# A gated cross-attention and feed-forward block: staging places for weights, and the order of the first loads and splits

## The diff under test

- The raw weight pieces get 8 places: two over the buffer of x of batch 2, six in a buffer of their own. The buffer of x of batch 1 no longer holds one.
- The third and fourth transposed pieces of batch 1 land in places of their own (over weight places 5 to 7) and their parts go where those of batch 0 went (`first_x`, `first_c`), so S of batch 1 can be computed whole before the transposes of batch 0. All four are loaded ahead of the weights.
- SyncE starts with Wz and Wt, which ScalarE issued before. x of batch 1 is loaded after five weight pieces and ctx of batch 1, and waits for no weight piece.
- Splits: both low parts of ctx of batch 0 are made by GpSimd, and the low parts of pieces 0 to 3 too (of these VectorE made one low part of ctx and pieces 1 and 3 before). VectorE's splits of pieces 4, 6, 12 and 8 and `sum_inputs(1)` stand at other points of its program.
- TensorE computes the second half of S of batch 1 before the transposes of batch 0, and the first feed-forward chunk of rows 0 to 127 between the second and third transposes. It waits for each weight piece at its first use.
- `att_prod` goes to its PSUM bank in place, and the compiler's scratch for DMA descriptors is set to 1024.

```diff
-    PLACES = 4
+    PLACES = 8
...
-        xb_all = sb("xb", [P, 2 * T * D + max(T * D, 3 * PLACE)])
-        xb = [xb_all[:, n * T * D:(n + 1) * T * D].rearrange("p (t d) -> p t d", t=T) for n in range(3)]
-        place = [xb_all[:, 2 * T * D + n * PLACE:2 * T * D + (n + 1) * PLACE] for n in range(3)]
-        place.append(xb_all[:, 2 * T * D - PLACE:2 * T * D])
+        xb = [sb(f"xb{n}", [P, T, D]) for n in range(3)]
+        w_raw = sb("w_raw", [P, (PLACES - 2) * PLACE])
+        xb_flat = xb[2][:, :, :].rearrange("p t d -> p (t d)")
+        place = [xb_flat[:, n * PLACE:(n + 1) * PLACE] for n in range(2)]
+        place += [w_raw[:, n * PLACE:(n + 1) * PLACE] for n in range(PLACES - 2)]
...
+        second_raw = [w_raw[:, 3 * PLACE + n * KH * C:3 * PLACE + (n + 1) * KH * C]
+                      .rearrange("p (k c) -> p k c", k=KH) for n in range(2)]
...
                 if b == 1:
                     sp.wait_ge(m_done, 1)
                     sp.wait_ge(wp_ready, 1)
-                    sp.wait_ge(w_split[3], 1)
...
+                elif p >= 5:
+                    for j in (2, 3):
+                        sp.wait_ge(t_lo_of(1, j), t_lo_count(1, j))
...
+            sp.dma_start(wz_raw, wz_t).then_inc(wt_wz_loaded, 16)
+            sp.dma_start(wt_raw, wt.rearrange("(t p) c -> p t c", p=P)).then_inc(wt_wz_loaded, 16)
...
-            load_t(1, 0)
-            load_t(1, 1)
-            for n in W_ORDER[0:4]:
+            for j in range(4):
+                load_t(1, j)
+            for n in W_ORDER[0:5]:
                 load_w(n)
             for t in range(T):
                 load_c(1, t)
-            load_t(1, 2)
-            load_t(1, 3)
-            for n in W_ORDER[4:7]:
-                load_w(n)
             for t in range(T):
                 load_x(1, t)
-            for n in W_ORDER[7:10]:
+            for n in W_ORDER[5:10]:
                 load_w(n)
...
+            c_low(0, 0)
             c_low(0, 1)
             rstd_x(0)
             t_low(1, 0)
+            t_low(1, 2)
+            rstd_group(0)
+            pool.wait_ge(x1_ready, 1)
             w_low(0)
-            rstd_group(0)
-            pool.wait_ge(gn_scale_ready, 1)
-            t_low(1, 2)
+            pool.wait_ge(x1_ready, 2)
+            w_low(1)
             w_low(2)
+            w_low(3)
             rstd_x1(0)
-            rstd_x(1)
             for i in range(1, NB):
                 c_low(i, 0)
+                if i == 1:
+                    rstd_x(1)
                 c_low(i, 1)
...
-            dve.wait_ge(c_hi, 1)
-            nc.vector.tensor_tensor(cs[1][:, 0, :], c_raw[:, 0, :], cs[0][:, 0, :].bitcast(F32), ALU.subtract)\
-                .then_inc(c_lo_vector, 1)
+            for j in range(1, 4):
+                t_low(0, j)
             x_stat(0)
-            dve.wait_ge(tanh_done, 1)
-            sum_inputs(0)
             dve.wait_ge(wp_hi, 1)
...
+            s_low(0)
+            dve.wait_ge(tanh_done, 1)
+            sum_inputs(0)
...
-            s_low(0)
+            att_sum(0)
             t_low(1, 1)
-            att_sum(0)
+            t_low(1, 3)
             y_stat(0)
-            w_low(1)
...
-            w_low(3)
...
-            t_low(1, 3)
             for i in range(1, NB + 1):
...
                 if i == 1:
                     x_stat(1)
+                    w_low(4)
...
-                if i == 1:
-                    sum_inputs(1)
-                    for n in (4, 6, 12):
-                        w_low(n)
                 fin_scalars(i - 1)
                 gate(i - 1, 0)
                 if i < NB:
                     att_sum(i)
                 if i == 1:
-                    w_low(8)
+                    w_low(6)
                 gate(i - 1, 1)
                 hct_low(i - 1, 0)
+                if i == 1:
+                    w_low(12)
+                    sum_inputs(1)
+                    w_low(8)
...
             sum_vars(0)
+            s_part(1, 1)
             pe.wait_ge(ident_ready, 1)
             for i in range(1, NB + 1):
                 transposes(i - 1, 0)
                 transposes(i - 1, 1)
-                if i < NB:
+                if i == 1:
+                    first_chunk(0, 0)
+                elif i < NB:
                     s_part(i, 1)
                 transposes(i - 1, 2)
                 transposes(i - 1, 3)
                 if i < NB:
                     gammas(i)
-                first_chunk(i - 1, 0)
+                if i >= 2:
+                    first_chunk(i - 1, 0)
...
-    nc = bacc.Bacc("TRN2", target_bir_lowering=False, num_devices=1)
+    nc = bacc.Bacc("TRN2", target_bir_lowering=False, num_devices=1, dynamic_dma_scratch_size=1024)
```

More of the change, by code:

```diff
@@ L98, in gated_block_kernel @@
         hct = split("hct", [P, T, P])
-        att_prod = sb("att_prod", [P, T, CE])
-        raw = xb_all[:, T * D:2 * T * D]
+        raw = xb[1][:, :, :].rearrange("p t d -> p (t d)")
         wt_raw = raw[:, 0:T * C].rearrange("p (t c) -> p t c", t=T)
@@ L166, in gated_block_kernel @@
         t_loaded = [sem(f"t{s}_loaded") for s in range(4)]
+        t_second = [sem(f"second_t{s}_loaded") for s in range(2)]
         c_loaded = [sem(f"ctx{t}_loaded") for t in range(T)]
@@ L201, in gated_block_kernel @@
         c_lo = sem("c_lo")
-        c_lo_vector = sem("c_lo_vector")
         s_half = sem("s_half")
@@ L251, in t_place @@
         def t_place(b, j):
-            return first_raw[j - 2] if b == 0 and j >= 2 else t_raw[j % 2][:, :, :]
+            if b <= 1 and j >= 2:
+                return (first_raw, second_raw)[b][j - 2]
+            return t_raw[j % 2][:, :, :]
         def t_landed(b, j):
-            if b == 0:
-                return t_loaded[j], 16
-            return t_loaded[j % 2], 16 * (2 * b + j // 2)
+            if b <= 1 and j >= 2:
+                return (t_loaded[j], t_second[j - 2])[b], 16
+            if b <= 1:
+                return t_loaded[j], 16 * (b + 1)
+            return t_loaded[j % 2], 16 * (2 + 2 * (b - 2) + j // 2 + 1)
         def t_parts(b, j):
-            if b == 0 and j >= 2:
+            if b <= 1 and j >= 2:
                 return [v[:, :, 0:C] for v in (first_c, first_x)[j % 2]]
@@ L282, in w_place @@
         def w_place(n):
-            at = W_ORDER.index(n)
-            return at if at < PLACES else (at - PLACES) % 3
+            return W_ORDER.index(n) % PLACES
         def w_before(n):
-            at = W_ORDER.index(n)
-            return 0 if at < PLACES else (at - PLACES) // 3 + 1
+            return W_ORDER.index(n) // PLACES
         def w_piece(n):
@@ L304, in load_t @@
             def load_t(b, j):
-                if b == 1 and j < 2:
-                    sp.wait_ge(t_lo_of(0, j), t_lo_count(0, j))
-                elif b >= 1:
+                if b in (1, 2) and j < 2:
+                    sp.wait_ge(t_lo_of(b - 1, j), t_lo_count(b - 1, j))
+                elif b >= 2:
                     before = (b, j - 2) if j >= 2 else (b - 1, j + 2)
@@ L313, in load_c @@
             def load_c(b, t):
[L314 to L317, removed]
                 if b >= 1:
+                    sp.wait_ge(c_lo, 2 * (b - 1) + t + 1)
                     sp.wait_ge(w_sum_ready, 2 * (b - 1) + t + 1)
@@ L325, in load_x @@
                     sp.wait_ge(wp_ready, 1)
-                    sp.wait_ge(w_split[3], 1)
                 elif b == 2:
-                    for p in range(3):
-                        sp.wait_ge(w_split[p], max(w_before(n) + 1 for n in W_ORDER if w_place(n) == p))
+                    for p in range(2):
+                        sp.wait_ge(w_split[p], 2)
                 elif b >= 3:
@@ L483, in t_high @@
                 act.wait_ge(landed, count)
-                if b == 1 and j < 2:
-                    act.wait_ge(s_half, 1)
-                elif b >= 1 and j < 2:
+                if b in (1, 2) and j < 2:
+                    act.wait_ge(s_half, b)
+                elif b == 1 or b >= 3 and j < 2:
                     act.wait_ge(s_done, b)
-                elif b >= 1:
+                elif b >= 2:
                     act.wait_ge(s_half, b + 1)
@@ L552, in w_high @@
                 nc.scalar.activation(hi, at, ACT.Copy).then_inc(w_hi, 1)
-            act.dma_start(wz_raw, wz_t).then_inc(wt_wz_loaded, 16)
-            act.dma_start(wt_raw, wt.rearrange("(t p) c -> p t c", p=P)).then_inc(wt_wz_loaded, 16)
             act.dma_start(gates[:, :], g_both.partition_broadcast(P)).then_inc(small_loaded, 16)
             act.dma_start(gn_wb[:, :, :], gn_cols).then_inc(gn_loaded, 16)
-            for j in range(4):
-                t_high(0, j)
+            t_high(0, 0)
             act.wait_ge(m_done, 1)
@@ L562, in _ @@
                 .then_inc(wm_hi, 1)
+            for j in range(1, 4):
+                t_high(0, j)
             act.wait_ge(small_loaded, 16)
@@ L568, in _ @@
             nc.scalar.activation(w_p[0][:, :, :], wp_raw, ACT.Copy).then_inc(wp_hi, 1)
+            s_high(0)
```

(35 more changed lines are left out.)

## The computation

```python
t = Wt @ ctx                                      # 256x256 on each batch
p, g = Wp @ layernorm(x), Wg @ ctx                # 256x256 each
att = sum(p * g) per group of 32 rows             # 8 groups
y = groupnorm(Wz_g @ (att * t)) * gn_w + gn_b + ctx
x1 = x + tanh(g_xattn) * y
h = (layernorm(x1) @ A.T) * combine               # top 2 of 8 experts, rank 16
out = x1 + tanh(g_ffn) * (layernorm(x1) @ W_base.T + b_base + 2 * h @ B)
```

## The kernel as it stood

| | before |
|---|---|
| median of the timed runs | 416.89 us |
| the profiled execution: its time, its span | 415.47 us, 413.5 us |
| granted TensorE clock, mean | 0.963 |
| busy in the span: PE, DVE, ACT, POOL | 89%, 65%, 35%, 42% |
| busy from 0 to 100 us: PE, DVE, ACT, POOL | 58.2, 76.3, 42.7, 43.0 us |
| the chain that ended last | PE 77%, DVE 12%, DMA 5%, ACT 2%, POOL 2% |

### Profiler output for the unedited kernel

How to read it: one execution, slowest core, us unless ns; L and a number is a source line. 1 busy time by engine, 2 the same in 40 slices (tenths; PEclk the granted TensorE clock), 3 DMA queues, 4 the chain that set the end, 5 groups by cost and what they waited for, 6 DMA issues and landing times.

```text
span 413.5 us, 5860 instructions
## 1 busy us (share of the span) xinstructions
PE 367.4 (89%) x2216; PEld 354.4 (86%) x2216; DVE 269.3 (65%) x668; ACT 145.8 (35%) x234; POOL 174.2 (42%) x94
## 2 busy tenths in 40 slices
PE   0956494476999999999999999999999999998996
PEld 0955394376999999989998999999999999898996
DVE  1986876899945497458765684659644974573421
ACT  3537352541441362243434154236414421215000
POOL 0242754644663437441944076324644290405000
PEclk9979598698999999999999999999999999999999
DMA  8983215724345013800481045402370001001111
GB/s 248 394 303 104 85 57 164 240 107 189 133 155 221 2 63 129 316 2 0 155 300 58 0 153 187 171 0 99 129 282 1 37 15 52 1 2 52 52 47 54
DMA packets 15516, 49.20 MB, mean 119 GB/s; under 512 B 2048, under 2 KB 3456, under 8 KB 15488
## 3 DMA queue, kind: packets, MB, share of 16 engines
q1 hardware_dynamic: 14784, 48.54, 32.9%
q10 hardware_dynamic: 704, 0.30, 0.3%
HBM read 40.44 MB, written 8.39 MB: 118 GB/s over the span
## 4 chain that ended last, share of the span: by engine, by line
PE 77%; DVE 12%; DMA 5%; ACT 2%; POOL 2%; issue 1%; SPq 0%; ACTq 0%; DVEq 0%
PE bank L910 67%; PE bank L1031 5%; PE bank L994 3%; DMA xb<-in_wt 2%; DVE xb L653 2%; DMA t_raw<-in_x_t 1%; DVE x_stats L638 1%; PE bank L938 1%; DMA xb<-in_x 1%; DVE w_ext_lo L664 1%; DVE cs_lo L828 1%; POOL t_c_lo L405 1%; ACT w_ext_hi L552 1%; POOL w_ext_lo L415 1%; DVE w_p_lo L834 1%
## 5 line engine op out<-in xcount | busy, mean ns | idle before, releaser
L910 PE MATMUL bank<-w_ext_hi,xt_hi 128*128 128x384 f32 (+1 forms) x384 | 132.7, 346 | 0.0
L910 PE MATMUL bank<-w_ext_hi,xt_lo 128*128 128x384 f32 (+1 forms) x384 | 130.8, 341 | 0.0
L910 PE MATMUL bank<-w_ext_lo,xt_hi 128*128 128x384 f32 (+1 forms) x384 | 130.7, 340 | 0.0
L910 PEld LDWEIGHTS bank<-w_ext_hi,xt_hi 128*128 128x128 f32 x384 | 72.8, 190 | 0.4
L910 PEld LDWEIGHTS bank<-w_ext_hi,xt_lo 128*128 128x128 f32 x384 | 72.8, 190 | 0.3
L910 PEld LDWEIGHTS bank<-w_ext_lo,xt_hi 128*128 128x128 f32 x384 | 72.7, 189 | 0.1
L435 POOL TENSOR_TENSOR xb<-xb,tf_bias 128x1024 f32<-128x1024 f32 x16 | 38.0, 2394 | 49.3 <-DVE hc L781 47.2
L405 POOL TENSOR_TENSOR t_c_lo<-t_raw,t_c_hi 128x1024 fp32r<-128x1024 f32 x14 | 32.4, 2311 | 60.3 <-ACT t_c_hi L490 59.6
L409 POOL TENSOR_TENSOR cs_lo<-c_raw,cs_hi 128x1024 fp32r<-128x1024 f32 x15 | 38.4, 2576 | 13.9 <-ACT cs_hi L496 13.9
L524 ACT ACTIVATE y<-xb,x_neg_mean 128x1024 f32<-128x1024 f32 x16 | 18.3, 1146 | 71.6 <-DVE x_var L743 71.6
L910 PE MATMUL bank<-t_c_hi,t_x_hi 128*128 128x258 f32 x120 | 36.1, 301 | 2.4 <-DVE t_x_lo L659 1.6
(11 more groups left out here) (124 smaller groups left out, 709.3 us busy)
## 6 DMA issues: line engine op xcount, KB each, us to landing
c_raw<-in_ctx SPq DMA_DIRECT2D x16, 512.0 KB, 5.0
xb<-in_x SPq DMA_DIRECT2D x16, 512.0 KB, 5.7
t_raw<-in_ctx_t SPq DMA_DIRECT2D x15, 512.0 KB, 5.0
t_raw<-in_x_t SPq DMA_DIRECT2D x15, 512.0 KB, 4.7
out<-xb SPq DMA_DIRECT2D x15, 512.0 KB, 2.8
xb<-in_w SPq DMA_DIRECT2D x8, 384.0 KB, 3.4
xb<-in_w SPq DMA_DIRECT2D x4, 392.0 KB, 10.2
y<-in_ctx_t SPq DMA_DIRECT2D x1, 512.0 KB, 8.6
```

The lines of the kernel that those rows point to most:

```text
L910: last = nc.tensor.matmul(dst, w_at(weights[a], k), m_at(moving[c], k), start=(k == 0 and (a, c) == PARTS[0]), stop=(k == total - 1 and (a ...
```

## Forecast, written ahead of the run

The prediction took VectorE's chain before TensorE's last wait to bound the kernel: gains of 3, 3, 4, 2 and 1 make 13 us, less 1 for GpSimd, net 12; 416.9 - 12 = 405 us, between 399 and 412.

## On the chip

The kernel now needs 3.1% less time.

| | before | after |
|---|---|---|
| median of the timed runs | 416.85 us (4 runs) | 403.64 us (4 runs, 402.53 to 404.15) |
| ratio to before, 95% interval | 1 | 0.9687 (0.9648 to 0.9725) |
| profiled execution: time, span | 415.47, 413.5 us | 402.53, 400.7 us |
| granted TensorE clock, mean | 0.963 | 0.974 |
| busy, 0 to 100 us: PE, DVE | 58.2, 76.3 us | 71.7, 75.3 us |

What follows compares the result with a forecast made beforehand.

Steps and rivals of the forecast that it cites:

- the end is set by VectorE's chain up to the row variances of batch 1: Before 102 us: VectorE's chain bounds the kernel; the change is worth what it moves the last TensorE wait forward, net 12 us.
- two weight splits go to GpSimd: 3: VectorE's chain ahead of the last wait: two weight splits, 2.0 and nearer 1 us, leave it for GpSimd; 3 us gained.
- the split of ctx goes too: about 3: VectorE's chain: its split of ctx before batch 0's chain leaves it; about 3 us gained.
- the start: Head of the program: 10.4 of TensorE's about 42 us idle before 102 us; no gain counted for it.
- 1 us up and 1 us down: Input sum of batch 1 may run shorter, 1 us gained; GpSimd's four weight splits in a row, 1 us taken off.
- 4 us for the `b_up` piece: Before batch 0's gate: VectorE's 3.7 us idle goes, as that piece is split later, when landed; about 4 us gained.
- 2 us for x of batch 1: VectorE's chain: x of batch 1 no longer waits behind a split; about 2 us gained.
- 1 us for the input sums of batch 1: VectorE: the 6.0 us input sum is only moved behind the gate and may run shorter there; 1 us gained.
- TensorE's new order: Reordered S product and first chunk fill the 6.4 us wait and the one before the gate, so TensorE can follow.
- The rival, GpSimd's queue as the new chain (419 us): Three more GpSimd splits ahead of batch 1's statistics delay first chunk and S's scaling; ends at 419 us; slower given 0.05.
- the 1 us that the sum took off for GpSimd: GpSimd's queue: it now makes four weight splits in a row ahead of the first chunk; 1 us taken off.

## Review

### Why the prediction was right, and where its reasons were wrong

The forecast was 405 us (399 to 412) and the kernel took 403.64. The frame held (TensorE's end moves with the last wait, and the last wait came forward), but two terms of the sum were worth nothing, others had the wrong size or the wrong cause, and a large one was missing.

- **Held: the end is set by VectorE's chain up to the row variances of batch 1.** They come 10.9 us earlier (85.83 against 96.71 us), and in eight kernels the rest of the span behind them is 314.9 or 316.4 to 316.8 us whatever was changed ahead of them. Not all of that chain is VectorE's: in five of the eight kernels VectorE idles 0.5 to 1.7 us near its end for ScalarE's last piece of y, which follows TensorE's product.
- **The main cause of the 13 us is the loads: what lands when, not who splits what.** With the landing places and the order of the loads alone, and every engine's own order as before, the kernel took 405.66 us: ratio 0.9736 against 0.9687 for the whole change. Of that, loading Wz and Wt first brings 2.5 us alone (413.6 us against 416.1) and 4.3 us on top of the rest (405.66 against 409.98, from different sets of runs; at the row variances it is 3.4 us). The places with the order of the other loads bring 6.1 us alone (409.98 us); how much of this is the places and how much the order was not tried.
- **Wrong: "two weight splits go to GpSimd: 3, the split of ctx goes too: about 3".** The prediction counted the splits' busy time as gain. With these three splits put back on VectorE the changed kernel took 403.04 us, no more than without (403.64), and the row variances came 1.0 us earlier. They took 3.1 us there, not the 6.3 of the kernel before (two of them ran beside GpSimd's own splits in the latter and beside none in the former), and VectorE's wait for the scaled S, which hangs on GpSimd's queue, fell by 2.3 us. Busy time that leaves a chain counts only if the chain doesn't then wait for the engine that got it.
- **Missing: the head of the program.** The prediction set the first 10.4 us of TensorE's idle time aside as "the start". Most of them (7.6 us) were VectorE's wait for Wt, which took 8.4 us to land beside other loads; loaded first it ends VectorE's first wait 4.7 us sooner (2.9 instead of 7.6 us), and the following split of ctx escapes the stretch (1.2 instead of 3.3 us). The forecast's 12 us were 6 us of the two failed terms and 6 us of the two waits in the next point (and 1 us up and 1 us down). The measured gain was 6.1 us of the places and later loads, 2.5 to 4.3 us of the head, and about 2 us that stay open. That the totals came out near is in part luck.
- **Near in size, not in cause: 4 us for the `b_up` piece, 2 us for x of batch 1.** Their waits (3.7 and 1.7 us) vanish with the landing places and the order of the later loads alone, with VectorE's order as before. Net they brought less there: the lead was 1.3 us behind x of batch 1 and 3.5 us behind the `b_up` split, as the two splits ahead of the latter stretched from 1.81 to 4.57 us. That the split stands later in VectorE's order is not needed: with that order as before around the gate, in the otherwise changed kernel, the row variances came at 85.78 us, against 85.83. The gate ends only 0.7 us sooner for starting sooner, since it then stands 5.6 us waiting for ScalarE's exponential. By the medians that kernel was 2.5 us slower (406.16 us), with overlapping intervals, so a gain from the order that the profiled execution doesn't show can't be excluded.
- **Too small, and not by the move: 1 us for the input sums of batch 1.** They take 2.48 us in the kernel after, 3.5 us less than the 5.96 before, and 2.47 us when they stand ahead of the gate again. With the loads alone they keep 5.95 us.
- **Not a cause: TensorE's new order.** It halves one wait (6.4 to 3.1 us) and moves no end. With the S product and the first chunk back where they were, the changed kernel took 402.5 us. A wait of TensorE that is followed by a longer chain elsewhere can be filled or left.
- **The rival, GpSimd's queue as the new chain (419 us),** was there in part: VectorE's wait for the scaled S rose from 1.4 to 3.5 us, more than the 1 us that the sum took off for GpSimd. It cost about what the moved splits gave. By the trace 2.8 us of GpSimd's lateness are a split of ctx of batch 1 that now stands ahead of the row deviation and could stand behind it; this was not tried.
- **Left open:** the 2 us between the kernel with the loads alone (405.66) and the whole change. The intervals of the two ratios overlap, but the row variances start 2.6 us earlier in the latter. Undoing TensorE's order, the division or the gate order alone leaves them within a microsecond of it. Either it takes two or more of these, or it is one of the changes of order that none of the kernels undid, such as GpSimd's, or the places of piece 4 and of batch 0's input sums in VectorE's. The input sums of batch 1 point there: they take 5.95 us with the loads alone and 2.47 to 2.48 us in every kernel that has the rest of the change.

### What to carry to other kernels

Before counting the busy time that leaves a chain, walk the chain from its first instruction and ask of each wait which load or which engine ended it: a small load at the head that shares its time with larger ones can delay much of what follows (here 4.7 us at the head were 2 to 3.4 us at the last wait), and a weight piece that waits for a place delays engines that never touch it. Work moved to another engine is worth what is left after that engine's own late answers. And two kernels with the same last wait can differ by what TensorE's clock does behind it.

### What the runs showed of the hardware

**The clock behind a wait.** In the 10 us behind the last wait the granted clock was 0.83 in five of eight kernels and 1.00 in three; 0.83 is a mixture of the two levels, 1.2 and 2.4 GHz. TensorE's waits just before were 3.0 to 3.7 us in the former and 2.4, 3.1 and 3.2 us in the latter, so the length of that wait alone does not tell. Each is one execution; whether a kernel always falls on the same side these runs don't show. Where the clock fell, the rest of the program took 1.5 to 1.9 us longer for the same matmuls. That is up to a seventh of the gain studied here, and all that sets two pairs of profiled spans apart (402.2 and 400.7 us with the row variances at 85.8 in both, 401.3 and 399.8 us with them at 84.8 and 84.9).

**VectorE beside GpSimd.** The same VectorE instruction takes two to three times as long where GpSimd is busy: the split of `b_up` 0.68 or 1.88 us, the two input sums 2.48 or 5.96. Small ones can grow far more. These two operations on 128 x 2 elements, just ahead of the row variances of batch 1 in the kernel after, took 0.16 us each in batch 0:

```profile
81.12 2.31 DVE L706 TENSOR_TENSOR att<-att 128x2 f32<-128x2 f32 x1
...
83.54 2.19 DVE L708 TENSOR_TENSOR att_w<-att,gn_tg 128x2 f32<-128x2 f32 x1
```

GpSimd's timeline in the same kernel has the two residual additions exactly there:

```profile
81.03 4.68 POOL L436 TENSOR_TENSOR xb<-xb,tf_bias 128x1024 f32<-128x1024 f32 x2 [1.56 <-DVE tf_bias L893]
```

Each small operation ends with one of GpSimd's: the first addition ends at 83.41 us and VectorE's first operation at 83.43, the second pair at 85.71 and 85.73. The Trainium skill, "GPSIMD Engine Reference", section "Key points", says that GpSimd shares its SBUF interfaces with VectorE and that they contend where a VectorE instruction has two SBUF inputs. These rows agree: both operations read two. The excess over 0.16 us each, 4.2 us in all, stands in the last stretch ahead of the row variances in the kernels before and after alike; taking it away was not tried.

**A small load beside large ones.** Wt (256 KB), issued by ScalarE at the same time as SyncE issued the 512 KB pieces, took 8.4 us to land. The Trainium skill, "DMA: Bandwidth & Descriptors", section "Issuing engines are not separate DMA queues", says that loads of all issuing engines interleave on the same 16 DMA engines. The runs agree: ahead of the others on SyncE's queue it landed in 3.4 us in the kernel after, and with Wz and Wt first as the only edit VectorE's wait for it ended at 4.9 instead of 9.6 us.
